# A graph network on one core: VectorE's scans and compares cut into pieces of half the size

### What is the reference?

```
# layer 0: a matrix per edge, made from its 16 attributes
ew   = (edge_attr @ W_e + b_e).reshape(E, 16, 16)
msg  = einsum('ei,eio->eo', x[src], ew)
x    = layernorm(x + segment_sum(msg, dst) / max(count, 1) + bias)
# layers 1 and 2 (16 -> 32 -> 16 features, relu between): eight relations
out  = h @ root + b
for r in range(8):
    mask = (edge_type == r)
    s    = segment_sum(h[src] * mask, dst);  cnt = segment_sum(mask, dst)
    out += (s / max(cnt, 1)) @ W[r]
# end
x    = layernorm(x + out)
```

### What does the change do?

Both compare loops go through the same columns in twice as many instructions: 8 of 224 elements instead of 4 of 448 in layer 0, and 4 of 256 instead of 2 of 512 in layer 2. The scans of layers 1 and 2 have 8 slots (120 elements) instead of 16 (240): 16 instead of 8 scans per chunk in layer 1, and 8 instead of 4 in layer 2. Those of layer 0 have 9 slots (135 elements) instead of 17 (255): seven of 9 slots and a last one of 5, instead of four. Semaphores are signalled as before, by the last piece.

```diff
-                for a in range(0, K * P, K * P // 4):
-                    cols = slice(a, a + K * P // 4)
+                for a in range(0, K * P, K * P // 8):
+                    cols = slice(a, a + K * P // 8)
                     ins = dve.tensor_scalar(above_first[j][:, cols], src_all[j][:, cols], first_key[:, 0:1], None,
                                             ALU.is_ge)
...
-                size = GROUP_F[n] if GROUP_F[n] < HID else HID // 2
+                size = FEAT // 2 + 1 if layer is L0 else FEAT // 2
                 for a in range(0, SLOTS[n], size):
-                    cols = slice(a * (K + 1), (a + size) * (K + 1))
+                    b = min(a + size, SLOTS[n])
+                    cols = slice(a * (K + 1), b * (K + 1))
                     ins = dve.tensor_tensor_scan(scanned[:, cols],
-                                                 keep[k % 2][:, a:a + size, :].rearrange("p f c -> p (f c)"),
+                                                 keep[k % 2][:, a:b, :].rearrange("p f c -> p (f c)"),
                                                  group_part[:, cols], 0.0, ALU.mult, ALU.add)
...
-                    for a in range(0, QT, QT // 2):
-                        rows_of = slice(a, a + QT // 2)
+                    for a in range(0, QT, QT // 4):
+                        rows_of = slice(a, a + QT // 4)
                         ins = dve.tensor_scalar(gabove[c % 2][:, rows_of, :], qrow_i[:, rows_of, :],
                                                 first_keys[:, c:c + 1], None, ALU.is_ge)
```

### Where does the old version spend its time?

One profiled execution on the slowest core, in us unless ns is written; L12 is line 12 of the kernel. 1 busy time (PEld: TensorE's weight loads), 2 busy tenths in 40 slices (PEclk: granted clock), 3 DMA queues, 4 the chain that ended last, 5 costly groups with the idle time before them and its releaser, 6 DMA issues.

```text
span 2043.1 us, 17731 instructions
## 1 busy us (share of the span) xinstructions
PE 1166.3 (57%) x4882; PEld 731.5 (36%) x4882; DVE 1309.6 (64%) x2408; ACT 877.9 (43%) x1821; POOL 1411.7 (69%) x1394
## 2 busy tenths in 40 slices
PE   3667877887614545544544155455555541777776
PEld 1323433333204434544544122222222211555555
DVE  5988899888735666666667155455455553566675
ACT  3646867665503344434434244344444411222232
POOL 4777776777647777777775377777777755766670
PEclk9979999998855555555555576677667765788778
DMA  6325555454312443344344212222222224444441
GB/s 203 85 64 123 127 124 137 113 125 104 74 24 43 115 115 98 95 114 110 85 114 113 78 31 40 34 37 40 40 36 35 39 37 107 127 125 124 121 133 48
DMA packets 227233, 180.67 MB, mean 88 GB/s; under 512 B 129772, under 2 KB 204882, under 8 KB 227034
## 3 DMA queue, kind: packets, MB, share of 16 engines
q1 hardware_dynamic: 176786, 139.46, 24.2%
q0 software_dynamic: 47664, 39.99, 12.0%
q10 hardware_dynamic: 2696, 0.23, 0.1%
HBM read 81.00 MB, written 102.37 MB: 90 GB/s over the span
## 4 chain that ended last, share of the span: by engine, by line
POOL 58%; issue 20%; PE 9%; DVE 8%; DMA 3%; ACT 2%; DVEq 0%; SPq 0%; ACTq 0%; POOLq 0%
POOL x_src L604 19%; POOL scratch L604 19%; POOL got L604 17%; PE ps_m L903 3%; POOL arena L686 1%; DVE scanned L1425 1%; PE ps_hist L912 1%; PE ps_hist L914 1%; ACT rows L994 1%; DMA group_sums<-rows 1%; DVE arena L1686 1%; DVE x_src L1702 1%; DVE x_src L1710 1%; DVE arena L1706 1%; PE ps_m L831 1%
## 5 line engine op out<-in xcount | busy, mean ns | idle before, releaser
L604 POOL DMA_INDIRECT x_src<-in_x,src_i x392 | 399.0, 1018 | 153.0 <-issue 132.9
L604 POOL DMA_INDIRECT got<-group_sums,last_of_src x392 | 400.0, 1020 | 126.1 <-issue 124.2
L604 POOL DMA_INDIRECT scratch<-group_sums,last_of_src x392 | 393.7, 1004 | 124.6 <-issue 123.9
L766 PE MATMUL ps_m<-w,turned 128*128 128x512 f32 (+1 forms) x616 | 373.6, 719 | 90.2 <-DVE prod_both L1439 67.6
L966 ACT ACTIVATE sign_out<-ps_hist,arena 128x392 f16<-128x392 f32 x392 | 227.3, 584 | 120.0 <-PE ps_hist L718 115.9
L1425 DVE TENSOR_TENSOR_SCAN scanned<-keep,group_part 128x240 f32<-128x240 bf16 (+1 forms) x448 | 259.2, 646 | 19.4 <-ACT rows L994 11.4
L686 POOL DMA_INDIRECT arena<-group_sums,gidx x200 | 211.3, 1056 | 86.0 <-issue 56.5
L821 PE MATMUL ps_turn<-ident,prod_both 128*128 128x128 f32 x224 | 60.9, 428 | 298.2 <-DVE prod_both L1590 298.2
L994 ACT ACTIVATE rows<-scanned 128x952 f32<-128x952 f32 (+2 forms) x84 | 190.7, 2270 | 38.6 <-DVE scanned L1425 38.6
L756 PE MATMUL ps_turn<-ident,padded 128*128 128x128 f32 x224 | 49.0, 359 | 247.7 <-DVE padded L1658 247.0
L1439 DVE TENSOR_TENSOR prod_both<-ps_m,rel 128x512 f32<-128x512 f32 x112 | 70.0, 625 | 187.7 <-PE ps_m L766 186.6
(11 more groups left out here) (222 smaller groups left out, 2191.4 us busy)
## 6 DMA issues: line engine op xcount, KB each, us to landing
group_sums<-rows SPq DMA_DIRECT2D x56, 896.0 KB, 6.0
group_sums<-rows SPq DMA_DIRECT2D x56, 476.0 KB
arena<-edge_src SPq DMA_DIRECT2D x28, 896.0 KB, 6.6
group_sums<-rows SPq DMA_DIRECT2D x28, 448.0 KB, 5.0
x_src<-in_x,src_i POOLq DMA_INDIRECT x392
got<-group_sums,last_of_src POOLq DMA_INDIRECT x392
scratch<-group_sums,last_of_src POOLq DMA_INDIRECT x392
x_src<-in_x SPq DMA_DIRECT2D x20, 280.0 KB
```

Of the source, the lines that this page charges most:

```text
L604: pool.indirect_dma_start(out=to[:, t, :], out_offset=None, in_=table, in_offset=bass.IndirectOffsetOnAxis(ap=of[:, k * K + t:k * K + t + ...
L766: mm = pe.matmul(ps_msg[g % 2][:, cols * t:cols * (t + at_once)], turns[:, g * P:(g + 1) * P], w[:, t:t + at_once, :], start=True, stop=True)
```

### What were the times without the change?

| | |
|---|---|
| time, median of 3 runs | 2035.69 (2031.16 to 2040.45) |
| the profiled execution: its own time, its span | 2044.9, 2043.1 |
| busy: PE (TensorE) | 1166.3 (57%) |
| busy: DVE (VectorE) | 1309.6 (64%), 2408 instructions |
| busy: ACT (ScalarE) | 877.9 (43%) |
| busy: POOL (GpSimd) | 1411.7 (69%), 1394 instructions |
| chain that ended last | POOL 58%, issue 20%, PE 9%, DVE 8% |
| of that chain, gathers of layers 0, 1, 2 (L604) | 19%, 17%, 19% |
| scans L1425 | 448 of them, 259.2 busy |
| granted TensorE clock, mean | 0.701 |

### What did the forecast say?

GpSimd's gathers were taken to fill the chain of waits in all three layers, with a second chain as long in layer 1. Layers 0, 1, 2 and ends gave 5 - 5 + 7 - 1 = 6 us faster: 2030 us, range 2014 to 2048.

### Faster or slower?

New time over old: 0.9965, so close to no change.

The kernel takes 2026.5 us with the change and 2031.24 us without it, medians of 20 runs each. The ratio is 0.9965, 95% interval 0.9951 to 0.9980: 4 to 10 us faster, 0.35%. The two medians alone are 4.7 us apart, 0.23%.

What follows compares the result with a forecast made beforehand.

Steps and rivals of the forecast that it cites:

- gathers wait for the ends of VectorE's pieces: All layers: a gather beside a VectorE scan waits for the end of a scan piece, 1.34 us long instead of 0.95.
- some 100 us of stretching in all: All three layers: stretching of gathers adds up to some 100 us, about 70 us of it beside scans and compares.
- layer 1 gains nothing and loses 5 us to a second chain: Layer 1: a chain through scan, TensorE and ScalarE, as long as 14 gathers, loses 0.2 us times 28, 5 us.
- the 0.01 to 0.05 us that was assumed: VectorE's scans: a piece's own share of the time is 0.01 to 0.05 us, as length is nearly all.
- layer 2 gains 7 us: Layer 2: it has slack before its gathers, so 7 us are won there.
- 8 us won at the scans of a layer and 2 us at the compares of all layers: Gathers wait for shorter pieces: 8 us removed per layer at the scans, and 2 us for the compares.
- five short scan periods of 0.28 us: Gathers beside scans: five periods of 0.28 us, 1.4 to 1.5 us from gather to gather, instead of 1.64 us.
- the 0.3 us assumed: Gathers beside scans: shorter pieces save 0.3 us per chunk of 14 gathers.
- layer 0 gains 5 us: Layer 0: VectorE's 27 us of waits for gathers take in the 8 to 18 us added, so 5 us are won.
- 0.05 to 0.12 was assumed: VectorE's compares: of 0.356 us each in a row, 0.05 to 0.12 us is down to the piece.
- the ends lose 1 us: At the ends: 1 us is lost, taken off layer 2's gain of 7 us.
- The forecast sum: Whole kernel: 5 - 5 + 7 - 1 = 6 us faster.

### Why the kernel gets 0.35% faster, and where the prediction was right and wrong

The main cause: a gather of GpSimd that begins during a VectorE scan waits for the end of that piece of the scan (0.92 us longer with 0.96 us of scan left, when the scan was made one piece). Shorter pieces took 12.5 us off the gathers' busy time in layer 2 (393.7 to 381.2 us), where they set the pace, and the layer's gathers became 12.4 us shorter from the first to the last (516.7 to 504.3 us). Layer 1 gave about 7 us of that back: with its short scans alone the kernel was 0.36% slower (0.05 to 0.67%), and with its scans put back at 240 elements and the rest of the change kept, layer 1 took 569.2 us instead of 576.6. -12 and +7 make -5; the medians say -4.7 us and the ratio -7. What the two profiles differ by beyond that lies mostly in layer 0, which took 551.2 to 563.0 us in four executions with the same code.

Point by point:

- That gathers wait for the ends of VectorE's pieces: right. With layer 2's scans in one piece of 960 elements the kernel took 1.28% longer, and each of the 27 gathers that began during such a scan waited nearly to its end. The amount of it was put too high: some 100 us of stretching in all, 70 of them beside scans and compares. The gathers' busy times before lie 83 us above the 0.944 us that an undisturbed gather takes, and of that about 45 us fell beside the scans and 10 beside the compares.
- That layer 1 gains nothing and loses 5 us to a second chain (scan, outer products, TensorE, ScalarE, scan): right. The chain is closed: a scan waits for ScalarE's copy of `rows`, and that stands behind products which VectorE starts only after the scan before. The layer lost about 7 us: the chain grew from 18.64 to 19.01 us a chunk, by 16 scans in 4.89 us instead of 8 in 4.50: 0.05 us per extra piece, the upper end of the 0.01 to 0.05 us that was assumed. Gathers busy 17 us less (400.0 to 383.0) shortened nothing but three chunks in which the gathers pause.
- That layer 2 gains 7 us, from 8 us won at the scans of a layer and 2 us at the compares of all layers: right in direction, too small. Its gathers took 12 us less in the changed kernel, and 17 us less with layer 1's scans put back at 240. Two terms were mis-sized. Layer 2's short scans alone brought 12 us (516.7 to 504.6). The short compares alone brought 9 us (516.7 to 507.6): some 2 us of that stood beside the compares, about as priced, and the rest is gathers that now fall elsewhere in VectorE's order, beside scans and other instructions that had not been changed. The prediction had no term for such a shift, and with both kinds short the two gains do not add up.
- That five short scan periods of 0.28 us, 1.4 to 1.5 us, would take the place of three long ones, 1.64 us, from one gather to the next: wrong. In layer 1 the 95 gathers that began during a short scan took 0.99 us on average, 1.29 us with the 0.30 us behind each, and not 1.4 or more; a period is 0.30 us. So a chunk gained more from the scans than the 0.3 us assumed: in layer 2, with its short scans alone, 12 / 28 = 0.4 us.
- That layer 0 gains 5 us, because VectorE's 27 us of waits for gathers there have room for the 8 to 18 us of added work: not borne out. VectorE's busy time in layer 0 rose by 17 us (459.1 to 476.1), of which the compares are 14.5, at 0.13 us per extra one where 0.05 to 0.12 was assumed. Its waits for gathers went to nothing, so the chain left the gathers, and a faster gather could bring no more. With layer 0's scans short alone the ratio was 0.9991 (0.9971 to 1.0010); no gain is shown.
- That the ends lose 1 us: not to be seen, since the stretch behind layer 2 took 371 to 377 us whichever part of the change was in.

The forecast sum, 6 us faster, came close to the measured one by luck: layer 2's term was too small by about what layer 0's was too large.

### What carries over to other kernels?

Where GpSimd's gathers set the pace, the length of a single VectorE instruction counts, not only VectorE's busy time: cut it, and read the gain from the busy time of the gathers. But price the pieces stage by stage. Where the same instructions lie on another closed chain as long as the gathers, as in layer 1, each extra piece lengthens that chain, and the cut should be left out: the change without it had the lowest median measured, 2022.53 us, though the interval of its ratio (0.9929 to 0.9972) still overlaps that of the whole change (0.9951 to 0.9980).

### What did the runs show of the hardware?

- With layer 2's scans in one piece of 2.16 us, the six gathers that began 0.05 us before a scan ran undisturbed (0.94 us), and the 27 that began during one waited nearly to its end. So which gathers are stretched depends on where they fall in VectorE's order, and relief in one place moves the others: with only the compares shortened, layer 2's gathers were stretched by about 9 us beside the scans instead of 12, though the scans were the same. With both kinds of short pieces layer 2's gathers took 504.3 us in one kernel and 499.3 us in another, with layer 2's code the same.
- An extra compare (int32 to f16, 224 elements) costs VectorE 0.13 to 0.16 us, about three times an extra scan of 120 elements (0.05 us).
- GpSimd pauses three times among the 392 gathers of a layer: 1.7 to 2.1 us each in layer 2, 1.3 to 7.0 us in layer 0. In all eight traces and all three layers they stand behind the 113th, the 225th and the 337th gather. What makes it pause is not shown.
